# Expert choice over two halves of the tokens, three scatter accumulators, and a reordered reload in a two-layer graph and mixture-of-experts kernel

## The chip, the cores and the metric

The kernel runs on one core of a Trainium2 chip. The core has five engines that work at the same time and meet at semaphores: TensorE (PE in the profile) multiplies matrices into PSUM, VectorE (DVE) and ScalarE (ACT) work elementwise and along rows, GpSimd (POOL) does elementwise work and issues the indirect DMAs, SyncE (SP) issues the plain ones. The metric is the device time of one execution in microseconds, the median over runs.

## The reference

Two layers on 1024 tokens of width 512. Each adds a graph convolution and a linear attention to x, and then a mixture of experts. The change touches the first layer's mixture of experts and the start of the second layer:

```python
# first layer's mixture: 16 experts, each chooses its 64 best tokens
probs = softmax(einsum('gsd,de->gse', xg, gate_w))
flat_probs = probs.transpose(2, 0, 1).reshape(16, 1024)
scores, tok_idx = jax.lax.top_k(flat_probs, 64)
toks = xf[tok_idx]
h = gelu(einsum('ecd,edh->ech', toks, w1) + b1[:, None, :])
y = (einsum('ech,ehd->ecd', h, w2) + b2[:, None, :]) * scores[..., None]
routed = zeros_like(xf).at[tok_idx.reshape(-1)].add(y.reshape(-1, 512))
shared = gelu(xf @ sw1 + sb1) @ sw2 + sb2
x = x + routed + shared
# second layer starts
xn = layernorm(x)
alpha, beta = xn @ wc, xn @ wn
sums = segment_sum(beta[dst], src)         # 16384 edges
counts = segment_sum(ones, src)
x = x + alpha + sums / counts[:, None] + bias + attention(xn)
```

## The kernel before

Tokens lie as 8 tiles of 128 partitions (T = 8), widths of 512 as 4 blocks (K = 4). X holds the running sum, XN the normalised rows, XT the normalised rows transposed, PS the eight banks of PSUM. Every engine has its own list of instructions, written out by hand in the order in which it runs them; an engine that waits holds all that stands behind it in its own list. Semaphores have names: `ey_ready0` counts the pairs of experts whose outputs PE has written, `ey_done0` those that DVE has scaled, and so on; the last digit is the layer.

The expert choice. After the first layer's attention, the router's logits go through a softmax (`router_softmax`), PE transposes the probabilities to one row of 1024 for each of the 16 experts between the first and the second of four groups of the shared expert's first half, and DVE copies them twice and picks the 64 best in eight rounds, each of which finds the eight largest of the row, then their places, then overwrites them:

```python
            for r in range(CAP // 8):
                s8 = sc0[:, r * 8:(r + 1) * 8]
                step(dve.max(s8, PTW))
                settle()
                step(dve.max_index(ix0[:, r * 8:(r + 1) * 8], s8, PTW))
                settle()
                step(dve.match_replace(PTW, s8, PTW, -1.0))
                settle()
```

Meanwhile PE runs the shared expert: first half (line 1207, four groups), second half (line 1215, eight tiles), ACT evicts each tile into XN (line 792) and POOL adds it to X (line 526). When the choice is done, PE turns the places and scores into columns, DVE copies them to `ic_pair`, `sc_pair` and `ic0`, and POOL gathers the chosen tokens from `tok_scratch` in eight pairs of experts (line 534).

The routed experts. For each pair PE transposes the gathered rows (`rows_T`), multiplies with the first weights (`hidden`, line 1248), transposes the hidden rows, and multiplies with the second (`rows_out`, lines 1264 and 1269); DVE scales the result by the scores (line 1849). Weights for seven experts are loaded ahead; SP loads expert 7 and those after it as pairs come out. POOL scatters the two experts' rows of each pair with an adding indirect DMA into two accumulators in DRAM (line 542), the even expert into the one that began as X plus the shared expert's rows, the odd one into the one that began as zeros. A scatter waits until the one before it on its accumulator has landed, and DVE's scaling for a pair waits for the scatters of two pairs before.

Towards the second layer. PE counts the edges of each source by 64 matmuls with a column of ones (`edges_by_source`, line 1188); DVE reduces the largest count (line 1851); POOL casts the counts to the type for matmuls (line 554). When all scatters have landed, SP loads the two accumulators back, in quarters of two tiles, into X and XN (line 419), DVE adds them (`add_routed`, line 1584) and normalises tile by tile (`norm`, line 1566), ACT takes the square roots and evicts the transposes, and PE transposes and projects (`wn_rows`, line 1392). The first four projections follow their tiles, the other four come after the last tile's transposes:

```python
            for m in range(T):
                transposes(2, m)
                if 1 <= m <= 4:
                    wn_rows(m - 1)
            for m in range(4, T):
                wn_rows(m)
```

ACT rounds each projection to `H_hi` and DVE splits off the rest, `H_lo` (line 1877); the graph multiplication of the second layer (line 964) starts when all eight are split. POOL adds the bias to X behind each normalised tile (`bias(2, 3)`, line 511).

## Time and profile before

| what | us |
|---|---|
| three runs: median (lowest to highest) | 866.3 (861.32 to 866.75) |
| the profiled execution, its own time | 866.32 |
| its span, first to last instruction | 864.6 |
| PE busy (share of the span) | 737.0 (85%) |
| DVE busy | 427.5 (49%) |
| ACT busy | 282.4 (33%) |
| POOL busy | 173.4 (20%) |
| mean granted clock of PE | 0.918 |

The busy shares are means over the whole span; each stage has its own limit. In the rows, "L1248" is line 1248 of the kernel before, out<-in are the names of what an instruction writes and reads (buffer numbers left out, so that XT is the gathered rows too, H holds the routed experts' work, and W and later hold their weights), and the bracket is the time that the engine sat idle ahead of the instruction, with what ended it. A matmul of float32 is recorded twice (x8 for four matmuls); a granted clock of 1.00 is 2.4 GHz and 0.50 is 1.2 GHz.

### The profile page before, as it was taken

The page shows a single profiled execution, that of the slowest core. Times are in us where ns is not written, and L with a number is a line of the kernel's source. Part 1 is how long each engine was busy: PE and PEld are TensorE (multiplying, and loading weights), DVE is VectorE, ACT ScalarE, POOL GpSimd, SP SyncE. Part 2 cuts the span into 40 slices and gives each one's busy share as a digit, 9 for nine tenths or more (in the row PEclk, how much of TensorE's full clock was granted, in tenths as well). Part 3 has the DMA queues.
Part 4 walks back from the last instruction along what each step waited for, and adds up shares of the span by engine and source line. Part 5 has one row for each costly group of instructions (what it writes and reads, how often), then busy time and mean ns, then how long its engine had stood idle before and what let it go on. Part 6 is the DMA issues. An engine that isn't in the chain of part 4 may idle for free.

```text
span 864.6 us, 12463 instructions
## 1 busy us (share of the span) xinstructions
PE 737.0 (85%) x3757; PEld 475.6 (55%) x3757; DVE 427.5 (49%) x924; ACT 282.4 (33%) x717; POOL 173.4 (20%) x169
## 2 busy tenths in 40 slices
PE   4799996999999759996889899999649898788785
PEld 3333443877876324493367788888525555354332
DVE  6587786504675922159253586432684112111137
ACT  3787875215513212201222353401212332222110
POOL 1012212000031433345100000000024544233110
PEclk9899998999987969956899999999759999899898
DMA  8600000000008359772010001000899999989734
GB/s 272 205 0 0 1 0 0 1 1 1 1 1 326 122 184 346 232 238 112 1 49 3 1 0 50 1 1 1 312 404 346 406 408 404 399 318 407 317 127 173
DMA packets 51156, 133.35 MB, mean 154 GB/s; under 512 B 9466, under 2 KB 10378, under 8 KB 51104
## 3 DMA queue, kind: packets, MB, share of 16 engines
q1 hardware_dynamic: 43984, 120.06, 36.6%
q0 software_dynamic: 7120, 12.61, 5.0%
q8 instruction: 31, 0.51, 0.2%
q14 instruction: 21, 0.17, 0.1%
HBM read 120.31 MB, written 20.97 MB: 163 GB/s over the span
## 4 chain that ended last, share of the span: by engine, by line
PE 67%; DVE 13%; DMA 11%; issue 3%; SPq 2%; ACT 2%; POOL 1%; ACTq 0%; DVEq 0%; POOLq 0%
PE PS L964 15%; PE PS L931 5%; PE PS L996 5%; PE PS L1054 4%; PE PS L1056 4%; PE PS L1392 4%; DMA W<-in_L_ffn_W_dram 4%; PE PS L1322 3%; PE PS L1066 3%; PE PS L1188 3%; PE PS L1381 3%; PE PS L1085 2%; DMA later<-in_L_ffn_W_dram 2%; PE PS L1087 2%; DMA CT<-in_L_ffn_W_dram 2%
## 5 line engine op out<-in xcount | busy, mean ns | idle before, releaser
L569 POOL DMA_INDIRECT XN<-tok_scratch,rows_i x31 | 31.9, 1029 | 239.6 <-DVE rows_i L2001 224.6
L931 PE MATMUL PS<-ident,XN 128*128 128x128 f32 x274 | 51.6, 319 | 30.3 <-DVE XN L1566 22.9
L1669 DVE TENSOR_SCALAR XN<-iota_h,edge_c 128x1024 f16 x156 | 66.9, 491 | 20.4 <-PE PS L1056 16.2
L931 PEld LDWEIGHTS PS<-ident,XN 128*128 128x128 f32 x274 | 39.9, 194 | 60.8 <-issue 50.6
L1054 PE MATMUL PS<-XN,B 128*128 x156 | 60.5, 388 | 7.2 <-ACT B L694 4.0
L1056 PE MATMUL PS<-XN,B 128*128 x156 | 60.4, 387 | 0.0
L1871 DVE COPY B<-PS 128x512 f32<-128x512 f32 x31 | 21.4, 691 | 74.4 <-PE PS L1381 46.3
L635 ACT ACTIVATE sd<-mv,epsc 128x1 f32<-128x1 f32 x40 | 11.6, 291 | 125.2 <-DVE mv L1551 95.9
L577 POOL DMA_INDIRECT chosen_scratch<-B,rows_i x31 | 31.2, 1007 | 88.3 <-DVE B L1871 75.0
L511 POOL TENSOR_TENSOR X<-X,BC 128x512 f32<-128x512 f32 x16 | 22.4, 1403 | 125.0 <-DVE XN L1566 117.7
L964 PE MATMUL PS<-W_hi,XT_hi 128*128 128x512 f32 x96 | 39.1, 407 | 2.2 <-DVE later L1919 2.2
L875 ACT ACTIVATE XN<-PS,BC 128x32 f32<-128x32 f32 (+1 forms) x88 | 17.5, 304 | 67.4 <-PE PS L931 67.4
L685 ACT ACTIVATE B<-iota_h,B 128x128 bf16<-128x128 f16 x117 | 38.4, 391 | 1.3
L964 PE MATMUL PS<-W_lo,XT_hi 128*128 128x512 f32 x96 | 37.5, 391 | 0.0
L964 PE MATMUL PS<-W_hi,XT_lo 128*128 128x512 f32 x96 | 37.5, 390 | 0.0
L694 ACT ACTIVATE B<-B,onescol 128x256 bf16 x78 | 32.2, 449 | 14.4 <-PE PS L1056 14.3
L1864 DVE COPY XN<-PS 128x256 f32<-128x256 f32 x19 | 8.1, 424 | 55.3 <-PE PS L1322 55.3
L1392 PE MATMUL PS<-W,XT 128*128 128x512 f32 x64 | 32.6, 666 | 2.0 <-DVE H_lo L1877 2.0
L1054 PEld LDWEIGHTS PS<-XN,B 128*128 x156 | 15.5, 99 | 34.0 <-issue 19.9
L826 ACT ACTIVATE XN<-PS 128x512 f32<-128x512 f32 x31 | 18.8, 606 | 46.5 <-PE PS L931 46.5
L996 PE MATMUL PS<-XT_hi,W_lo 128*128 128x512 f32 x96 | 32.4, 390 | 0.9 <-issue 0.9
L1577 DVE TENSOR_TENSOR X<-X,PS 128x512 f32<-128x512 f32 x16 | 10.9, 684 | 38.0 <-PE PS L964 38.0
(388 smaller groups left out, 1667.0 us busy)
## 6 DMA issues: line engine op xcount, KB each, us to landing
later<-in_L_ffn_W_dram SPq DMA_DIRECT2D x48, 512.0 KB, 11.3
W<-in_L_ffn_W_dram SPq DMA_DIRECT2D x42, 512.0 KB, 13.8
CT<-in_L_ffn_W_dram SPq DMA_DIRECT2D x40, 512.0 KB, 15.6
later<-in_L_ffn_w_dram SPq DMA_DIRECT2D x20, 512.0 KB, 7.9
W<-in_L_ffn_w_dram SPq DMA_DIRECT2D x12, 512.0 KB, 9.9
CT<-chosen_scratch SPq DMA_DIRECT2D x8, 512.0 KB, 7.2
W<-in_L_mix_w_qkv_dram SPq DMA_DIRECT2D x3, 1024.0 KB, 11.7
X<-in_x_dram SPq DMA_DIRECT2D x4, 512.0 KB, 5.7
```

The source lines that it names most:

```text
L569: pool.indirect_dma_start(G1[u], None, toks[1], bass.IndirectOffsetOnAxis(ap=rows_i[:, 0, c:c + 1], axis=0), bounds_check=N - 1, oob_is_er ...
L577: pool.indirect_dma_start(chosen_d, bass.IndirectOffsetOnAxis(ap=rows_i[:, 1, c:c + 1], axis=0), Y1[u], None, bounds_check=2 * N - 1, oob_ ...
L685: ins = act.activation(away[:, j, :], iota_h[:, m * P:(m + 1) * P], ACT.Abs, bias=minus_dst[:, j:j + 1])
L694: act.activation(onehot_d[:, slots, :], away[:, pair, :], ACT.Relu, bias=onescol[:, 0:1], scale=-1.0).then_inc(S("onehot_d_ready"), 1)
L931: return pe.transpose(PS[0:w, bank, c0:c0 + rows], in_, ident[0:rows, 0:rows])
L964: ins = pe.matmul(PS[:, base + m % 4, 0:width], left[:, m, :], right, start=(n == 0), stop=(n == len(pairs) - 1))
L996: ins = pe.matmul(PS[:, base + i % 4, :], w, x, start=(j == 0), stop=(j == len(parts) - 1))
L1054: pe.matmul(banks[0], targets, onehot_s[:, slot, 0:512].rearrange("p a n -> p (a n)"), start=False, stop=True, skip_group_check=True)
L1056: ins = pe.matmul(banks[1], targets, onehot_s[:, slot, 512:1024].rearrange("p a n -> p (a n)"), start=False, stop=True, skip_group_check=True)
L1066: ins = pe.matmul(PS[:, 4 + m % 2, :], XT[:, k, m * P:(m + 1) * P], W[:, 3, k, :], start=(k == 0), stop=(k == K - 1))
L1392: ins = pe.matmul(PS[:, 4 + m % 4, :], XT[:, k, m * P:(m + 1) * P], W[:, 3, k, :], start=(k == 0), stop=(k == K - 1))
L1669: ins = dve.tensor_scalar(onehot_s[:, ds((v & 1) * 4 + j, 1), :], iota_h[:, :], edge_c[:, 0, ds(group * 4 + j, 1)], None, ALU.is_equal)
```

## The change

The choice runs over two halves. DVE writes the probabilities side by side for tokens 0 to 511 and 512 to 1023, PE transposes them to 32 rows of 512 in the middle of the first group of the shared expert, and DVE picks the 64 best of each half in the same eight rounds, the first of them straight from PSUM, the last without overwriting. The two sorted lists of an expert are merged: PE turns both to columns, reverses the second half's list with a matmul (`turned` is a permutation), and DVE takes at each place the larger of the two, its index with it. These matmuls stand inside the second half of the shared expert, ahead of its fourth and fifth tile. The odd experts' indices are moved to the lower partitions by one more matmul, ahead of the first gathered rows, for the scatter (`ic_odd`).

There are three accumulators: X, the shared expert's rows in XN, and zeros. Expert e scatters into number e modulo 3. POOL's eight additions are gone. The reload brings back three parts, the third into H, and DVE adds twice for each tile.

The casts of the counts move from POOL to ACT, the bias additions on POOL wait for all normalised tiles, each projection follows the next tile's transposes, and ACT's rounding and DVE's split follow each projection inside the loop over the tiles. DVE's reciprocal of the counts moves behind the first tile.

What stands in a row on PE from the first to the second half of the shared expert and on to the gathered rows (PR the probabilities, ixf and sc the indices and scores, B the buffer of the merge). Before:

```order
L1207 MATMUL PS<-XT,W 128x512 x4
L931 MATMUL PS<-ident,PR 16x128 x8
L1207 MATMUL PS<-XT,W 128x512 x12
L1215 MATMUL PS<-W,B 128x512 x16
L931 MATMUL PS<-ident,ixf 64x16
L1222 MATMUL PS<-ident,ixf 64x8
L1224 MATMUL PS<-ident,sc 64x8
```

and after, on the same engine at the same place:

```order
L1217 MATMUL PS<-XT,W 128x512 x2
L941 MATMUL PS<-ident,PR 32x128 x4
L1217 MATMUL PS<-XT,W 128x512 x14
L1236 MATMUL PS<-W,B 128x512 x6
L1226 MATMUL PS<-ident,ixf 64x16
L1226 MATMUL PS<-ident,sc 64x16
L1226 MATMUL PS<-ident,ixf 64x16
L1226 MATMUL PS<-ident,sc 64x16
L1236 MATMUL PS<-W,B 128x512 x2
L1231 MATMUL PS<-B 128x16
L1236 MATMUL PS<-W,B 128x512 x8
L1242 MATMUL PS<-B,ident 64x8
```

The transposes moved two matmuls earlier, and the work on the choice moved from behind the second half (x16) to between its tiles (x6, x2, x8).

What stands in a row on DVE from the last scaled pair to the first normalised tile of the second layer (CT the counts, X the sum). Before:

```order
L1849 TENSOR_SCALAR H<-PS,sc_pair 128x512 x2
L1851 TENSOR_REDUCE most<-CT 128x1
L1853 ISA
L1855 RECIPROCAL rcnt<-PS 128x8
L1584 TENSOR_TENSOR X<-X,XN 128x512
L1549 BN_STATS st<-X 128x6
L1551 BN_AGGR mv<-st 128x2
```

and after:

```order
L1880 TENSOR_SCALAR H<-PS,sc_pair 128x512 x2
L1882 TENSOR_REDUCE most<-CT 128x1
L1884 ISA
L1600 TENSOR_TENSOR X<-X,XN 128x512
L1600 TENSOR_TENSOR X<-X,H 128x512
L1564 BN_STATS st<-X 128x6
L1566 BN_AGGR mv<-st 128x2
```

A second addition has joined each tile, and the reciprocal, which waits for PE's edge counts, no longer stands ahead of the first addition; it follows the first tile's normalisation.

What stands in a row on PE at the end of the projections. Before:

```order
L1392 MATMUL PS<-W,XT 128x512 x4
L931 MATMUL PS<-ident,XN 128x128 x4
L1392 MATMUL PS<-W,XT 128x512 x4
L931 MATMUL PS<-ident,XN 128x128 x12
L1392 MATMUL PS<-W,XT 128x512 x16
```

and after:

```order
L1408 MATMUL PS<-W,XT 128x512 x4
L941 MATMUL PS<-ident,XN 128x128 x4
L1408 MATMUL PS<-W,XT 128x512 x4
L941 MATMUL PS<-ident,XN 128x128 x4
L1408 MATMUL PS<-W,XT 128x512 x8
```

Where the transposes of the last three tiles stood together ahead of four projections, each tile's transposes now stand ahead of one projection, and two projections close the row.

The diff, cut to what the text speaks of:

```diff
+ACCS = 3
...
-        accs = [nc.dram_tensor(f"acc{b}_scratch", (N, D), F32).ap() for b in range(2)]
+        accs = [nc.dram_tensor(f"acc{b}_scratch", (N, D), F32).ap() for b in range(ACCS)]
...
-        sc0 = sb("sc0", [E0, CAP])
-        ix0 = sb("ix0", [E0, CAP], U32)
-        ixf0 = sb("ixf0", [E0, CAP])
-        ic0 = sb("ic0", [CAP, E0], I32)
+        sc0 = sb("sc0", [2 * E0, CAP])
+        ix0 = sb("ix0", [2 * E0, CAP], U32)
+        ixf0 = sb("ixf0", [2 * E0, CAP])
+        ic_odd = sb("ic_odd", [CAP, PAIRS], I32)
...
-        PT = B1[0:E0, 2048:3072]
-        PTW = B1[0:E0, 3072:4096]
+        PTW = B1[0:2 * E0, 2048:2048 + N // 2]
+        turned = B1[:, 2560:2560 + P]
+        best = B1[:, 2688:2688 + 4 * PAIRS].rearrange("p (a h e) -> p a h e", a=2, h=2)
...
-            sp.wait_ge(*count("rows_added", T))
+            sp.wait_ge(*count("x_biased1", T))
             sp.dma_start(accs[0].rearrange("(t p) d -> p t d", p=P), X[:, :, :]).then_inc(S("acc_out"), 16)
+            sp.wait_ge(*count("rows_scaled", T))
+            sp.dma_start(accs[1].rearrange("(t p) d -> p t d", p=P), XN[:, :, :]).then_inc(S("acc_out"), 16)
...
-            for b in range(2):
-                sp.wait_ge(*count(f"scattered{b}", 16 * PAIRS))
+            for b in range(ACCS):
+                sp.wait_ge(*count(f"scattered{b}", 16 * len(range(b, E0, ACCS))))
             for q in range(T // 2):
-                for b, dst in enumerate((X, XN)):
+                for b, dst in enumerate((X, XN, H)):
...
-            for m in range(T):
-                pool.wait_ge(*count("x_biased1", m + 1))
-                pool.wait_ge(*count("rows_scaled", m + 1))
-                pool.tensor_tensor(X[:, m, :], X[:, m, :], XN[:, m, :], ALU.add).then_inc(S("rows_added"), 1)
...
-            pool.wait_ge(*count("acc_out", 32))
+            pool.wait_ge(*count("ic0_ready", 2))
+            pool.wait_ge(*count("acc_out", 16 * ACCS))
             for p in range(PAIRS):
                 pool.wait_ge(*count("ey_done0", p + 1))
                 for b in range(2):
-                    if p >= 1:
-                        pool.wait_ge(*count(f"scattered{b}", 16 * p))
-                    pool.indirect_dma_start(accs[b], bass.IndirectOffsetOnAxis(ap=ic0[:, 2 * p + b:2 * p + b + 1], axis=0),
-                                            Y0[p % 2][b * CAP:(b + 1) * CAP, :], None, compute_op=ALU.add
-                                            ).then_inc(S(f"scattered{b}"), 16)
+                    e = 2 * p + b
+                    if e >= ACCS:
+                        pool.wait_ge(*count(f"scattered{e % ACCS}", 16 * (e // ACCS)))
+                    pool.indirect_dma_start(accs[e % ACCS], bass.IndirectOffsetOnAxis(
+                        ap=(ic_odd if b else ic_pair)[0:CAP, p:p + 1], axis=0), Y0[p % 2][b * CAP:(b + 1) * CAP, :], None, compute_op=ALU.add
+                                            ).then_inc(S(f"scattered{e % ACCS}"), 16)
...
-            for m in range(T):
-                if m == 0:
-                    pool.wait_ge(*count("ey_ready0", PAIRS))
-                pool.tensor_copy(AT[:, m, :], CT[:, m, :]).then_inc(S("counts_rounded"), 1)
             pool.wait_ge(*count("biases_added", 1))
+            pool.wait_ge(*count("xn_ready2", T))
             bias(2, 3)
...
-            norm(2, 1)
-            for m in range(T):
+            act.wait_ge(*count("ey_ready0", PAIRS))
+            for m in range(T):
+                act.activation(AT[:, m, :], CT[:, m, :], ACT.Copy).then_inc(S("counts_rounded"), 1)
+
+            def round_rows(m):
                 act.wait_ge(*count("h_ready1", m + 1))
                 act.activation(H_hi[:, m, :], PS[:, 4 + m % 4, :], ACT.Copy).then_inc(S("h_rounded1"), 1)
+
+            norm(2, 1, lambda m: round_rows(m - 2) if m >= 2 else None)
+            for m in range(T - 2, T):
+                round_rows(m)
...
-                if i == 1:
-                    pe.wait_ge(*count("probs_ready0", 1))
-                    for m in range(T):
-                        ins = tr(m // 4, (m % 4) * P, PR[:, m, 0:E0], E0)
-                    ins.then_inc(S("pT_ready"), 1)
                 if i == 3:
                     pe.wait_ge(*count("logit_shifted0", 1))
                 for k in range(K):
+                    if i == 0 and k == 2:
+                        pe.wait_ge(*count("probs_ready0", 1))
+                        for m in range(T // 2):
+                            ins = tr(0, m * P, PR[:, m, E0:3 * E0], 2 * E0)
+                        ins.then_inc(S("pT_ready"), 1)
...
             for m in range(T):
+                if m == 3:
+                    pe.wait_ge(*count("top_ready", 1))
+                    for b in range(2):
+                        for a, best_of in enumerate((ixf0, sc0)):
+                            ins = pe.matmul(PS[b * CAP:(b + 1) * CAP, 1, 2 * a * PAIRS:2 * (a + 1) * PAIRS], best_of[:, :],
+                                            ident[0:2 * E0, b:2 * E0:2], start=True, stop=True, skip_group_check=True)
+                    ins.then_inc(S("scT_ready"), 1)
+                if m == 4:
+                    pe.wait_ge(*count("top_ready", 2))
+                    pe.matmul(PS[:, 2, 0:2 * PAIRS], turned, best[:, :, 1, :], start=True, stop=True,
+                              skip_group_check=True).then_inc(S("scT_ready"), 1)
                 if m >= 4:
                     pe.wait_ge(*count("rows_scaled", m - 3))
...
-            pe.wait_ge(*count("top_ready", 1))
-            tr(0, 0, ixf0[:, :], CAP)
...
             pe.wait_ge(*count("rows_scaled", T))
             pe.wait_ge(*count("ic0_ready", 1))
+            pe.matmul(PS[0:CAP, 5, 0:PAIRS], ident[:, CAP:P], chosen, start=True, stop=True,
+                      skip_group_check=True).then_inc(S("scT_ready"), 1)
...
+                if m == 3:
+                    pe.wait_ge(*count("deg_done", 2))
                 if m >= 4:
                     pe.wait_ge(*count("h_done1", m - 3))
...
                 transposes(2, m)
-                if 1 <= m <= 4:
+                if m >= 1:
                     wn_rows(m - 1)
-            for m in range(4, T):
-                wn_rows(m)
+            wn_rows(T - 1)
...
-                    dve.wait_ge(*count(f"x_in{m // 2}", 48))
-                step(dve.tensor_tensor(X[:, m, :], X[:, m, :], XN[:, m, :], ALU.add))
-                settle()
+                    dve.wait_ge(*count(f"x_in{m // 2}", 16 + 16 * ACCS))
+                for part in (XN, H):
+                    step(dve.tensor_tensor(X[:, m, :], X[:, m, :], part[:, m, :], ALU.add))
+                    settle()
...
-            both = PS[0:E0, 0:2, :].rearrange("p a b -> p (a b)")
-            step(dve.tensor_copy(PT, both))
-            step(dve.tensor_copy(PTW, both))
-            settle()
...
-                step(dve.max(s8, PTW))
-                settle()
-                step(dve.max_index(ix0[:, r * 8:(r + 1) * 8], s8, PTW))
-                settle()
-                step(dve.match_replace(PTW, s8, PTW, -1.0))
-                settle()
+                left = PTW if r else PS[0:2 * E0, 0, :]
+                step(dve.max(s8, left))
+                settle()
+                step(dve.max_index(ix0[:, r * 8:(r + 1) * 8], s8, left))
+                if r < CAP // 8 - 1:
+                    step(dve.match_replace(PTW, s8, left, -1.0))
+                settle()
...
+            dve.tensor_copy(best.rearrange("p a h e -> p (a h e)"), PS[:, 1, 0:4 * PAIRS]).then_inc(S("top_ready"), 1)
+            dve.wait_ge(*count("top_ready", 2))
+            dve.wait_ge(*count("scT_ready", 2))
+            index_b, score_b = PS[:, 2, 0:PAIRS], PS[:, 2, PAIRS:2 * PAIRS]
+            step(dve.tensor_tensor(first_half, best[:, 1, 0, :], score_b, ALU.is_ge))
+            step(dve.scalar_tensor_tensor(index_gap, best[:, 0, 0, :], -float(N // 2), index_b, ALU.add, ALU.subtract))
+            step(dve.tensor_tensor(sc_pair[:, :], best[:, 1, 0, :], score_b, ALU.max))
...
+            dve.wait_ge(*count("scT_ready", 3))
+            dve.tensor_copy(ic_odd[:, :], PS[0:CAP, 5, 0:PAIRS]).then_inc(S("ic0_ready"), 1)
...
-                    for b in range(2):
-                        dve.wait_ge(*count(f"scattered{b}", 16 * (p - 1)))
+                    for e in (2 * p - 4, 2 * p - 3):
+                        dve.wait_ge(*count(f"scattered{e % ACCS}", 16 * (e // ACCS + 1)))
...
-            norm(2, add_routed)
-
-            for m in range(T):
+            def split_rows(m):
                 dve.wait_ge(*count("h_rounded1", m + 1))
...
+            def after_tile(m):
+                if m == 0:
+                    dve.wait_ge(*count("deg_ready", T + 1))
+                    dve.reciprocal(rcnt[:, :], PS[:, 7, 0:T]).then_inc(S("deg_done"), 1)
+                if m >= 3:
+                    split_rows(m - 3)
+
+            norm(2, add_routed, after_tile)
+            for m in range(T - 3, T):
+                split_rows(m)
```

## Rows read from the trace of the kernel before

**Rows 1.** Chain of waits, 262 to 319 us: start us, us, what.

```profile
266.65 6.43 PE PS L1207 x8
...
273.99 1.21 DVE B L1814
...
307.40 0.19 DVE ixf L1827
...
309.13 1.30 POOL XT L534
...
314.22 1.13 PE PS L931 x4
...
318.46 0.62 PE PS L931 x3
```

**Rows 2.** Timeline around the choice: DVE, PE, ACT.

```profile
268.24 0.29 DVE L1806 TENSOR_TENSOR PR<-PR,pr_ 128x128 f32<-128x128 f32 x1
...
285.04 14.00 PE L1215 MATMUL PS<-W,B 128*128 128x512 f32 x32 [0.78 <-ACT B L785]
...
299.07 0.60 ACT L792 ACTIVATE XN<-PS 128x512 f32<-128x512 f32 x1 [1.12 <-PE PS L1215]
```

**Rows 3.** Timeline from the routed experts to the reload.

```profile
325.84 1.51 POOL L542 DMA_INDIRECT acc_scratch<-H,ic  x1 [6.65 <-DVE H L1849]
...
355.45 1.95 PE L1248 MATMUL PS<-later,H 128*64 128x256 f32 x16 [0.96 <-DMA later<-in_L_ffn_w_dram]
...
376.13 1.40 POOL L542 DMA_INDIRECT acc_scratch<-H,ic  x1 [0.31 <-issue]
...
384.35 7.88 POOL L554 CAST AT<-CT 128x1024 fp32r<-128x1024 f32 x8
...
379.89 0.37 SPq L419 DMA_DIRECT2D X<-acc_scratch  x1
...
369.69 8.67 DVE L1851 TENSOR_REDUCE most<-CT 128x1 f32<-128x8192 f32 x1
```

**Rows 4.** Chain of waits, 317 to 440 us.

```profile
363.71 23.53 PE PS L1188 x128
...
387.46 5.32 DVE X L1584
...
399.22 4.91 PE PS L1392 x8
404.13 0.44 PE PS L931 x4
404.57 3.43 PE PS L1392 x8
...
420.49 16.70 PE PS L1392 x32
...
439.37 1.02 PE PS L964 x2
```

**Rows 5.** Timeline of DVE, two of the reloaded rows' additions.

```profile
395.79 0.69 DVE L1584 TENSOR_TENSOR X<-X,XN 128x512 f32<-128x512 f32 x1
...
397.96 0.69 DVE L1584 TENSOR_TENSOR X<-X,XN 128x512 f32<-128x512 f32 x1
```

**Rows 6.** DVE's groups by shape, 255 to 312 us.

```profile
L1820 DVE MAX8 sc<-B 16x8 f32<-16x1024 f32 x8 | 9.7, 1216 | 0.3
```

**Rows 7.** Two stretches: busy time of each engine, granted clock, DMA share, GB/s.

```profile
336.00:350.00 14.00, 12.97 (x77) 6.78 (x78) 2.35 (x5) 4.24 (x15) 5.42 (x5) 1.00 1.05 377
396.00:404.00 8.00, 6.98 (x17) 3.70 (x18) 7.68 (x15) 1.56 (x4) 4.33 (x3) 0.62 0.00 1
```

**Rows 8.** DMA queues while the sums are reloaded, 380 to 394 us.

```profile
DMA packets 2474, 4.81 MB, mean 344 GB/s; under 512 B 128, under 2 KB 128, under 8 KB 2473
```

**Rows 9.** All transfers that write or read the accumulators, landing.

```profile
DMA to landing us min/median/max: 3.5/6.5/10.2
```

**Rows 10.** The eight reload transfers of line 419, landing.

```profile
DMA to landing us min/median/max: 4.1/7.4/10.2
```

33 lines of the change are left out of this document (18 added, 15 removed).

## The prediction

> **What bounds the kernel now.** I read three views, in this order. The chain of waits gives the engine that the end hangs on at each moment. It names PE for two thirds of the span, but not in the stretch that the change touches. From 273.99 to 309.13 us the chain is DVE's expert choice and then the gather that needs it [rows 1]. The timeline of that stretch shows who waits: PE is through the shared expert's second half at 299.04, ACT through the last eviction at 299.67, and the first gathered rows are there some 14 us later [rows 2]. The timeline after it shows the scatters running behind the routed experts: PE's pairs wait for weights by at most 0.96 us and end at 363.71, but the last scatter goes out at 376.13 and the reload at 379.89 [rows 3, 4]. That lag is covered by PE's edge counting, 23.53 us up to 387.24 [rows 4]. Then comes a gap: the first addition of reloaded rows takes 5.32 us on the chain, beside POOL's casts [rows 3, 4], where later ones take 0.69 [rows 5]; the first projection starts only at 399.22, and four of the eight projections stand behind the last normalised tile and start at 420.49 [rows 4]. So three things end last here: the choice, the reloaded first tiles, and the order of the projections.
>
> **The change, step by step.** The sum is made against the profiled execution: span 864.6 us, own time 866.32, the median of the three runs being 866.3.
>
> Step A, the choice. The router's probabilities are finished at 268.53 [rows 2], before PE is half way through its first group of the shared expert (266.65 + 6.43/2 = 269.9 [rows 1]), so the earlier transposes wait for nothing. Four instead of eight take half of the 0.91 us between that group's end, 273.08, and the copy at 273.99: DVE starts at 270.3. The two copies of 1.2 us are gone. Each search now reads 512 elements of 32 partitions instead of 1024 of 16. No row shows a search of 512; DVE's addition over 512, 0.69 [rows 5], is nearest in length, and a search of 1024 takes 1.22 [rows 6]. With 0.02 to the next issue and 0.08 for a match load, 8 x 0.71 + 8 x 0.79 + 7 x 0.79 = 17.5 us, where eight rounds took 31.0. Choice and cast end at 288.1. From above: were 1.2 us a price by the instruction, 29.6 us, a rival below.
> But PE must now serve the choice, in its own order. It comes to the new matmuls after three tiles of the second half, at 285.04 + 3 x 1.75 - 0.45 = 289.8, so DVE waits 1.7 us for PE and not the reverse. The way from the cast's end, 307.59, to the gather, 309.13, is 1.5 us now; in the new order there are 0.6 for the eight matmul records, a copy, the reversing matmul a tile later (292.3) and six short DVE operations, so indices at 293.2 and the first gather at 293.5. The first two pairs' rows took 5.1 us from there (309.13 to 314.22), so they are in at 298.6, and PE gets to them only after the shared part: 299.04 + 0.4 for the new matmuls + 0.65 for ACT's last eviction + 0.2 for the odd experts' matmul = 300.3. Of the 16 us taken from DVE some become slack. Before, 4.24 us lay between the second pair's transposes (314.22) and the first hidden transposes (318.46); PE had been idle ahead of them, and the first four transposes of 1.13 took twice those later (0.44), so I take 3.2: 300.75 + 3.2 = 303.95. **Gain 14.5**, bounds 13.4 (4.24 kept) and 14.9.
> POOL's removed additions cost nothing on the path. X leaves for its accumulator behind the weight loads, at 273, and XN at 300.3. XN's store stands on SP's queue ahead of the load of expert 7, which waits for the first pair anyway; 2 MB at the 344 to 377 GB/s of [rows 7, 8] are 6 us, so cost 0. POOL's gathers are in front of the wait for the stores, its scatters come after the first pair.
>
> Step B, three accumulators. A scatter waits for its third predecessor, not its second. Before, the two chains gave 16 scatters from 325.84 to 379.89, 6.76 us a pair, above PE's pair: 318.46 to 363.71 is 5.66. Now 7.4 to 9.7 us lie between two scatters of one accumulator (5.7 + 1.7, or twice 5.7 less 1.7, POOL's spacing), against a median landing of 6.5 [rows 9]; they keep pace. Price: in the loaded stretch the DMA share is 1.05 at 377 GB/s [rows 7], and two more scatters fall into it, 0.13 MB each, 0.35 us by bytes. **Loss 0.7**, bounds -1.0 (the longest wait vanishes) and 5.3 (R2). The last pair ends at 363.71 - 14.5 + 0.7 = 349.9, the edge count at 373.4.
>
> Step C, the reload. Last scaling done 350.7, scatters 351.5 and 353.2, landed at 359.7 with 6.5 us. The reload is 12 transfers of 512 KB. At 344 GB/s [rows 8] one takes 1.5 us; the first three, with 4.1 for the first, the shortest of [rows 10], and 1.5 for each next, are in at 366.8. DVE's reduction of the counts, 8.67 us [rows 3] from 350.7, is over by then. Two tiles, each with the period of 2.17 between two additions in [rows 5] and one more addition of 0.7, take 5.7: first tile normalised at 372.5, 0.9 us ahead of the edge count's end. DVE then waits for the count, and the second tile is normalised 0.25 + 2.9 later, 376.55. PE wants that tile's transposes (0.8) before the first projection: 377.3. From count to projection it is 3.9 us where it was 387.24 to 399.22, 12.0: **gain 8.1**. The casts that stood beside DVE's first addition are on ACT; there they end at 358 if ACT takes POOL's 7.88 us [rows 3], and at twice that still before the first square root, so cost 0.
>
> Step D, the projections. All now follow their tile without waiting for the last one. The first takes 4.91 (the granted clock is 0.62 in that stretch [rows 7], so the 1.2 GHz level for most of it), then 7 x 3.43 with six transposes of 0.44: 31.6 us, where 399.22 to 437.19 was 38.0 [rows 4]: **gain 6.4**. DVE needs 2.9 + 0.7 a tile, below PE's 3.87, so PE keeps the pace, narrowly. POOL's bias additions move behind all eight normalisations, beside the last splits on DVE. [Rows 3, 4] show one such meeting: DVE's addition was held 4.6 us beyond its 0.69 by POOL's remaining casts. I take 0, since a split takes one of its operands from PSUM, and keep 4.6 for the range. The tail of 2.18 us (437.19 to 439.37) stays.
> On this place a page of the Trainium skill, "SBUF — State Buffer", section "Who interferes with whom", says that a DVE instruction with two SBUF inputs contends with a GpSimd instruction that reads SBUF, and one with a single SBUF input doesn't. The 5.32 us agree with its first half; by its second half the splits go free and the sum is 838, by the row alone it could be 842.6.
>
> **Sum:** 14.5 - 0.7 + 8.1 + 6.4 = 28.3 us; what follows (the layer's matmuls, its routing, its weight loads) hangs on this point and moves as a block. 866.3 - 28.3 = **838.0**.
>
> **The rivals.**
> R1, the reload ends last in place of the scatter chain. For it: half as many bytes again, and 0.9 us of slack at the first tile. If the last scatter and the first tile's transfers land with the longest time of [rows 9, 10], 10.2, instead of 6.5 and 7.1: 363.4 + 10.2 + 5.7 = 379.3, 5.9 beyond the count: 844. Against it: by then the next stage's weights are nearly in.
> R2, the routed experts become bound by the DMA engines. For it: a share of 1.05 already [rows 7]. If the last five pairs run at the scatters' old 6.76 instead of 5.7: 5 x 1.06 = 5.3, so 843. Against it: PE's waits so far are under 1 us a pair.
> Beside R2 stands the Trainium skill, "DMA: Bandwidth & Descriptors", section "Issuing engines are not separate DMA queues": DMAs of all engines run on the same 16 DMA engines and interleave. By that rule, a third accumulator overlaps landing times and adds no bandwidth, which R2 prices; the share of 1.05 agrees.
> R3, the halving isn't one. If a search costs by the instruction, the choice takes 8 x 1.25 + 15 x 1.31 = 29.6 us and ends at 300.1; PE stands at its fourth tile from 289.8, and 10.3 us of step A are lost: 848. Against it: DVE's addition over 512 has little more than half the time of a search over 1024.
> R4, slower than before. Three read-modify-write scatters in flight could slow each other and the weights. Each accumulator has at most six in series, from 310.5 on. To eat the whole gain the last must land 29 us later than 359.7, at 389: (389 - 310.5)/6 = 13 us each, twice today's 6.5. At 15 us the last lands at 400.5 and the time is near 878. Against it: the longest landing, under the same weight stream, is 10.2.
>
> **How the numbers follow.** Forecast 0.61, with its own range 833 to 843 (B's vanished wait, a first projection at full clock and A's 14.9 below; the splits' 4.6 above). R1 0.18, R2 0.12, R3 0.05, R4 0.03; 0.01 is left for anything else that leaves the time unchanged. The three runs before differ by 5 us (861.32 to 866.75), which moves the lower end to 832. The range 832 to 848 takes in R1 to R3. Under 1%, 8.7 us, is about what a measurement of this kernel can't tell from no change: faster 0.95, same 0.02, slower 0.03.
>
> **What would show it.** A: searches of about 0.7 us; no wait of PE for DVE at the fourth tile of the shared expert's second half; gathered rows transposed near 300. B: the last scatter landed before 362. C: DVE's reciprocal of the counts waiting for PE, not PE for the first tile; no addition above 1 us. D: projections 3.9 us apart, with no gap after the second. I am wrong if PE waits for the choice, if DVE still waits for the reload when the edge count ends, or if the pairs stretch above 6 us.

## Result, and the profile after

The changed kernel takes **841.43 us** (median of 4 runs, 839.16 to 845.43) against 866.52 for the kernel before on the same chip: ratio 0.9724, 95% interval 0.9667 to 0.9781, faster. The profiled execution took 839.16, its span 837.0, at a mean granted clock of 0.932. Forecast were 838.0 (832 to 848).

Lines are now those of the changed kernel. Its chain of waits from the router to the routed experts (start us, us, what) stands against [rows 1]:

```profile
267.24 3.60 PE PS L1217 x4
270.84 0.85 PE PS L941 x4
...
290.46 0.34 PE PS L1226 x8
...
300.78 0.69 PE PS L941 x4
...
304.62 0.99 PE PS L941 x6
```

DVE's choice and the gather are gone from it: PE now runs through but for short waits for ACT's and DVE's evictions, and the first hidden transposes (318.46 before) start at 304.62. DVE's timeline in the same stretch, with the end of the softmax, one round of the choice, its end, and the wait for PE, against [rows 2, 6]:

```profile
268.83 0.29 DVE L1823 TENSOR_TENSOR PR<-PR,pr_ 128x128 f32<-128x128 f32 x1
271.73 0.69 DVE L1840 MAX8 sc<-PS 32x8 f32<-32x512 f32 x1 [2.61 <-PE PS L941]
...
272.53 0.68 DVE L1842 FIND_INDEX8 ix<-sc,PS 32x8 uint32<-32x512 f32 x1
...
273.19 0.67 DVE L1844 MATCH_REPLACE8 B<-sc,PS 32x512 f32<-32x512 f32 x1
...
288.33 0.18 DVE L1847 CAST ixf<-ix 32x64 f32<-32x64 uint32 x1
290.87 0.19 DVE L1849 COPY B<-PS 128x32 f32<-128x32 f32 x1 [2.36 <-PE PS L1226]
```

A search over 512 takes 0.67 to 0.69 us (1.22 over 1024), and at the end DVE waits 2.36 us for PE, not PE for DVE. The chain further on, against [rows 4]:

```profile
351.00 24.08 PE PS L1198 x128
375.09 0.21 DVE rcnt L1909
...
379.33 4.78 PE PS L1408 x8
384.12 0.44 PE PS L941 x4
384.55 3.44 PE PS L1408 x8
...
403.92 6.88 PE PS L1408 x16
...
412.98 12.05 PE PS L974 x52
```

The reload does not appear in it; yet DVE's timeline shows how narrowly. With it stand POOL's last three scatters and SP's first reload transfer, against [rows 3]:

```profile
350.38 1.40 POOL L548 DMA_INDIRECT acc_scratch<-H,ic_odd  x1 [0.30 <-issue]
352.09 1.40 POOL L548 DMA_INDIRECT acc_scratch<-H,ic_pair  x1 [0.30 <-DVE H L1880]
356.72 1.40 POOL L548 DMA_INDIRECT acc_scratch<-H,ic_odd  x1 [3.24 <-DMA acc_scratch<-H,ic_pair]
...
361.86 0.37 SPq L428 DMA_DIRECT2D X<-acc_scratch  x1
...
369.80 0.69 DVE L1600 TENSOR_TENSOR X<-X,XN 128x512 f32<-128x512 f32 x1 [9.41 <-DMA H<-acc_scratch]
...
374.49 0.55 DVE L1581 TENSOR_SCALAR XN<-X,mv,rs 128x512 f32<-128x512 f32 x1
375.09 0.21 DVE L1909 RECIPROCAL rcnt<-PS 128x8 f32<-128x8 f32 x1
```

The first tile is normalised at 375.04, the edge count ends at 375.08: a tie where the prediction had 0.9 us of slack. (In a second execution of the same kernel, run e9, the tile is there first, and DVE waits 2.06 us for the count; so the tie is that of one execution.)

One measure serves for all that follows: the **stretch** from the last router instruction on DVE (268.83) to the first matmul of the second layer's graph multiplication (412.98). It holds nearly all that the change touches: 144.15 us, and 171.13 before (439.37 - 268.24), so 26.98 gained. What lies ahead of it varies from execution to execution, by 2.7 us between two of this kernel (run e9). The stretch itself varies less, but it varies: 144.15 and 145.00 in the same two.

### The profile page after: what moved, and what is told of

Same layout as the page of the kernel before. It is cut to its first block, busy times and chain, and to the rows that moved or that the text cites. A ratio compares the mean times of both kernels' runs of the same rounds, so it can differ in the third digit from the quotient of the medians.

```text
span 837.0 us, 12460 instructions
## 1 busy us (share of the span) xinstructions
PE 730.3 (87%) x3753; PEld 472.9 (57%) x3756; DVE 412.0 (49%) x936; ACT 290.0 (35%) x725; POOL 153.7 (18%) x153
## 4 chain that ended last, share of the span: by engine, by line
PE 72%; DMA 11%; DVE 9%; issue 3%; SPq 2%; ACT 2%; POOL 0%; ACTq 0%; DVEq 0%; POOLq 0%
PE PS L974 15%; PE PS L941 5%; PE PS L1006 5%; PE PS L1064 4%; DMA W<-in_L_ffn_W_dram 4%; PE PS L1066 4%; PE PS L1408 3%; PE PS L1336 3%; PE PS L1076 3%; PE PS L1198 3%; PE PS L1395 3%; PE PS L1217 2%; PE PS L1095 2%; PE PS L1097 2%; DMA later<-in_L_ffn_W_dram 2%
## 5 line engine op out<-in xcount | busy, mean ns | idle before, releaser
L520 POOL TENSOR_TENSOR X<-X,BC 128x512 f32<-128x512 f32 x16 | 20.4, 1292 | 143.6 <-DVE XN L1581 143.6
L697 ACT ACTIVATE B<-B,onescol 128x256 bf16 x78 | 32.2, 449 | 14.4 <-PE PS L1066 14.3
L1408 PE MATMUL PS<-W,XT 128*128 128x512 f32 x64 | 30.0, 616 | 0.0
```

Source lines behind the costliest of these rows:

```text
L697: act.activation(onehot_d[:, slots, :], away[:, pair, :], ACT.Relu, bias=onescol[:, 0:1], scale=-1.0).then_inc(S("onehot_d_ready"), 1)
L1408: ins = pe.matmul(PS[:, 4 + m % 4, :], XT[:, k, m * P:(m + 1) * P], W[:, 3, k, :], start=(k == 0), stop=(k == K - 1))
```

## Experiments

All changes are made to the changed kernel. "Median" is over the runs of a batch; the stretch is that of the profiled execution.

**e1: the choice alone undone.** The searches, transposes and turning matmuls of the kernel before are put back:

```diff
-                left = PTW if r else PS[0:2 * E0, 0, :]
-                step(dve.max(s8, left))
+                step(dve.max(s8, PTW))
...
+            pe.wait_ge(*count("top_ready", 1))
+            tr(0, 0, ixf0[:, :], CAP)
```

> The changed kernel with the choice undone alone: rows of 1024 on 16 partitions, two copies ahead, the places turned after the second half; the three accumulators, the reload and the new order of projections stay. Theory: the choice's gain stands by itself and passes through undiminished. In the trace of the changed kernel the hidden transposes of the first pair came 13.8 us earlier (304.62 against 318.46), so this kernel should lie 13.5 to 14.5 us above it, near 855, with its first hidden transposes at 318 to 319 and the wait of PE for the gathered rows back at 13 to 14 us. Rival: part of what the choice saved was taken back later (the last scatter or the reload ending last); then this kernel loses less than 11 us, and is below 852.5.

Median 857.04 (10 runs), stretch 158.44: 14.3 us come back. From the softmax (269.81 here) to the first hidden transposes it is 50.15 us again (50.22 before, 35.79 changed):

```profile
319.96 0.99 PE PS L936 x6
```

Step A stands by itself.

**e12: the halving kept, its matmuls on PE moved back** behind the second half of the shared expert:

```diff
-                if m == 3:
-                    pe.wait_ge(*count("top_ready", 1))
...
+            pe.wait_ge(*count("top_ready", 1))
+            for b in range(2):
+                for a, best_of in enumerate((ixf0, sc0)):
```

> The changed kernel with the matmuls that turn and reverse the choice moved on PE from inside the second half of the shared expert (ahead of its fourth and fifth tile) to behind it; the halved choice itself stays. Theory: half of the choice's gain is the placement, since PE is through the second half only at 299 us, 10 us after DVE has chosen: the gathers go out at 301 to 302 instead of 294.1, and the first hidden transposes come 5.5 to 7 us later (304.62 in the changed kernel): stretch from the probabilities to the graph multiplication 149.5 to 151.5 us. Rival: the gathers were hidden behind the second half anyway, and only what DVE and PE save counts: then less than 3 us are lost, under 147.2.

Median 849.78, stretch 155.09: 10.9 us lost, more than either theory gave. The gather goes out 7.4 us later, at 299.76, as expected. But then PE stands idle, as the chain says, and two windows (us, busy time of PE, PEld, DVE, ACT, POOL, granted clock, DMA share, GB/s) show what that costs:

```profile
299.76 6.73 DMA XT<-tok_scratch,ic_pair
306.49 0.04 issue
306.53 2.18 PE PS L941 x8
308.71 3.64 PE PS L1260 x16
```

```profile
298.00:304.00 6.00, 0.65 (x4) 0.49 (x4) 0.92 (x8) 0.09 (x1) 3.33 (x4) 0.83 0.86 301
304.00:310.00 6.00, 3.47 (x16) 2.25 (x18) 0.00 (x0) 1.19 (x2) 3.46 (x4) 0.50 0.88 276
```

Behind the idle time PE is granted 0.50, the 1.2 GHz level, and eight transposes and the first hidden matmuls take 5.82 us, where the changed kernel had 1.23 and 1.97. Of the 10.9 us, 10.0 are there at the first hidden transposes: 7.4 of the gather and 2.6 of the low clock. So most of step A hangs on the placement: of its 14.3 us, 10.9 go if PE serves the choice late. The placement needs the halving, though: at the old pace the choice ended at 307.59, and PE was through all eight tiles at 299.04.

**e2 and e5: two accumulators instead of three**; in e5 the zeros are still stored, unread. The core of both:

```diff
-ACCS = 3
+ACCS = 2
-                for b, dst in enumerate((X, XN, H)):
+                for b, dst in enumerate((X, XN)):
-                for part in (XN, H):
+                for part in (XN,):
```

> The changed kernel with two accumulators (X, and the shared expert's rows) instead of three: no zeros stored, 8 reload transfers instead of 12, one addition a tile. Theory: with two, the scatters fall behind PE's pairs again (6.76 us a pair before, 5.8 in the changed kernel), the last goes out at 363 to 366 instead of 356.7, and the reload, not the edge count, ends last: the first tile normalised at 378 to 380 instead of 375.04. Time 844.5 to 848. Rival: the third accumulator's own traffic and additions (2 MB stored, 2 MB loaded, 0.69 us a tile) cost what it brings; then this kernel is at 840 to 842.5, and the edge count still ends at 375 with the first tile done by then.

> As the kernel with two accumulators, but the 2 MB of zeros are still stored to DRAM at the start, where no one reads them. It tells where the 4.9 us went by which two accumulators beat the changed kernel. In the profiles, 1.0 us of it lies behind the router's probabilities (143.14 us from their end to the graph multiplication, 144.15 in the changed kernel), and 3.2 us before them (265.62 against 268.83). Theory: the 3.2 us belong to the missing store of zeros, which shares the DMA engines with the first loads; then with the store back the probabilities end at 268 to 270 again and the time is 839 to 841, about 1 us under the changed kernel. Rival: the store has no part in it (the first 42 us differ by 0.4 us only; PE's granted clock in 250 to 255 us was 0.90 with two accumulators and 0.50 in the other five traces); then this kernel stays at 835.5 to 838. In both, the pairs of routed experts take 45.2 us up to the edge count, as before, not 46.4.

My theory of e2 fell: median 836.51, stretch 143.14, **shorter** than with three. In e5 837.44 and 142.76, so no part of the store of zeros shows, and that theory fell too. The scatters do fall behind as I thought, and the reload does end last, as the timeline of e5 shows:

```profile
346.25 23.91 PE L1198 MATMUL PS<-onescol,CT 128*128 128x1 f32 x128
...
358.91 1.40 POOL L548 DMA_INDIRECT acc_scratch<-H,ic_odd  x1 [0.30 <-issue]
...
367.98 0.69 DVE L1600 TENSOR_TENSOR X<-X,XN 128x512 f32<-128x512 f32 x1 [6.65 <-DMA XN<-acc_scratch]
...
371.22 0.55 DVE L1581 TENSOR_SCALAR XN<-X,mv,rs 128x512 f32<-128x512 f32 x1
```

Counted from its softmax (266.10), the last scatter goes out at 92.8 (87.9 with three) and the first addition at 101.9 (101.0), but the first tile is normalised at 105.7 (106.2): 4.9 us at the scatters have become nothing. With three, the last scatter takes 5.1 us to the reload instead of 3.7, the reload 7.9 us to the first addition instead of 5.3, with a third transfer in it, and the second additions of the first two tiles take some 1.4 more. And the routed experts' pairs, from the first hidden transposes to the edge count, take 45.2 us (46.3 with three; 46.2 to 46.6 in e1, e3, e4, e7 and e9): PE's waits for weights sum to 2.0 us here, 3.1 in the changed kernel, 2.0 before. The largest of them in the changed kernel, and the one at the same place in e2:

```profile
330.40 0.40 PE L1262 MATMUL PS<-later,H 128*64 128x256 f32 x1 [1.22 <-DMA W<-in_L_ffn_w_dram]
325.58 0.40 PE L1259 MATMUL PS<-later,H 128*64 128x256 f32 x1 [0.49 <-DMA W<-in_L_ffn_w_dram]
```

**e10: two accumulators again, beside e9, the changed kernel again** (no edit; for e10 that of e2).

> The changed kernel once more, beside the kernel with two accumulators on the same chip. So far it had a median of 841.43 and that one of 836.51, though from the router's probabilities to the graph multiplication their traces differ by 1.0 us only. Theory: some 3 us of the difference lie before the changed part, where PE's granted clock between 250 and 255 us was 0.50 in six traces and 0.88 to 1.00 in four, and so fall to an execution by chance; then this kernel's median can be anywhere from 838 to 843, and its stretch from the probabilities to the graph multiplication is again 143.5 to 145. Rival: the 3 us belong to the kernel; then its median is 840.5 to 842.5 again and that of two accumulators 4 to 6 us lower.

> The kernel with two accumulators and no zeros once more, beside the changed kernel. Theory: the third accumulator is worth nothing: what it saves in waiting for scatters (the last one goes out at 87.9 instead of 92.9 us behind the probabilities) it gives back in four more transfers of the reload, eight more additions and pairs that are 1.1 us longer; from the probabilities to the graph multiplication 142.5 to 143.5 us, 0.5 to 1.5 under the changed kernel in the same batch. In the time the two can differ by that and by 3 us of chance either way. Rival: the first comparison was luck, and the third accumulator is worth the 1 to 4 us that the waits of POOL suggest: then this kernel's stretch is over 144.5.

The changed kernel: median 838.83, stretch 145.00; two accumulators: 837.02 and 141.72, which is 3.3 us less, where I had expected 0.5 to 1.5. Not all of this belongs to the accumulators. From the softmax to the first hidden transposes both kernels do the same, and still it is 35.79 us in the first profile of the changed kernel, 35.07 in e9, and 35.08, 34.96 and 34.38 in e2, e5 and e10; PE's granted clock in the 6 us behind the softmax was 0.68 in the first profile and 0.80 in e9. From the first hidden transposes on, the stretch has 108.36 and 109.93 us left with three accumulators, and 108.06, 107.80 and 107.34 with two. So the third is ahead in no pair of these traces. But what it costs, 0.3 to 2.6 us, is hardly clear of the 1.6 between the two executions of the changed kernel, and the times of single executions overlap (837.95 to 845.43 and 831.89 to 841.26 over both batches).

```profile
372.14 0.21 DVE L1909 RECIPROCAL rcnt<-PS 128x8 f32<-128x8 f32 x1 [2.06 <-PE PS L1198]
```

In e9, as this line of DVE shows, the edge count ends last, not the first tile.

What lies ahead of the stretch differs by chance too: the router's softmax ends 2.7 us earlier in e9 than in the first profile of the very same kernel. The window 250 to 255 us, of the first profile:

```profile
250.00:255.00 5.00, 5.00 (x20) 4.32 (x19) 2.04 (x6) 0.78 (x2) 1.32 (x2) 0.50 0.00 0
```

and of e9:

```profile
250.00:255.00 5.00, 5.00 (x32) 4.64 (x31) 3.59 (x8) 0.78 (x2) 1.29 (x1) 0.86 0.00 0
```

PE is busy throughout in both, but at another granted clock (0.50 and 0.86), and gets through 20 and 32 matmuls. Of all fourteen traces seven show 0.50 there: that of before, five of eight with three accumulators and one of five with two. So chance alone can make this difference, but whether it falls as often with either number of accumulators isn't shown, and the medians are to be read with that.

**e3: the old order of the projections** (PE, and with it ACT's rounding and DVE's splits behind all tiles):

```diff
-                if m >= 1:
+                if 1 <= m <= 4:
                     wn_rows(m - 1)
-            wn_rows(T - 1)
+            for m in range(4, T):
+                wn_rows(m)
```

> The changed kernel with the old order of the projections alone: four follow their tiles, four come after the last transposes; ACT rounds and DVE splits after all tiles are normalised. Theory: in the kernel before the fifth projection waited for the first one's split, which stood behind the last normalised tile on DVE, and then ran at a low clock: 37.97 us for what takes 31.47 in the new order. That comes back whole, and with it 1.2 us of a slow start of the graph multiplication: 847.5 to 849.5, PE idle 4 to 5 us ahead of the last four projections. Rival: the gap before came from DVE being late with the normalised tiles (its first addition was held for 5.32 us, its tiles came late), which the changed kernel doesn't have; then only 2 to 3 us come back, 843.5 to 844.5.

Median 846.97, stretch 148.01: 3.9 us, between the two. The wait for the first split is back, and from the end of the fourth projection to the start of the fifth it is 4.74 us, the same as in the kernel before, as the theory says. But the last four then run at full clock, in 13.99 us:

```profile
401.86 13.99 PE PS L1408 x32
```

Two windows of e3, the gap and the first of the last four:

```profile
397.50:401.90 4.40, 1.20 (x10) 0.75 (x8) 1.59 (x4) 3.27 (x8) 2.60 (x3) 1.00 0.00 0
401.90:408.00 6.10, 6.10 (x15) 2.75 (x16) 2.29 (x4) 1.15 (x3) 6.10 (x6) 1.00 0.01 3
```

and the same place in the kernel before:

```profile
416.00:420.50 4.50, 1.30 (x11) 0.85 (x9) 1.56 (x4) 3.23 (x8) 1.26 (x1) 0.85 0.00 0
420.50:426.00 5.50, 5.50 (x7) 2.40 (x8) 1.63 (x3) 0.59 (x2) 0.00 (x0) 0.50 0.02 3
```

The same idle time in the gap (3.2 us of each window), but 0.50 behind it there and 1.00 here: four projections took 16.70 us before and 13.99 in e3. In e6 below, which has the old order too, they took 13.99 again. From the first projection to the graph multiplication e3 takes 3.4 us more than the changed kernel, and the kernel before 6.5; so the order is worth 3.4, and 2.7 of the rest are the low clock. That this was the clock of one execution, and not something in the kernel before, is likely by e3 and e6, but there is one trace of before only.

**e7: the casts of the counts back on POOL**:

```diff
-            act.wait_ge(*count("ey_ready0", PAIRS))
-            for m in range(T):
-                act.activation(AT[:, m, :], CT[:, m, :], ACT.Copy)
...
+                pool.tensor_copy(AT[:, m, :], CT[:, m, :])
```

> The changed kernel with the casts of the counts back on POOL, behind its scatters and its reduction of the largest count. Theory: the casts hold DVE's additions as they did before (5.32 us for one of 0.69): POOL gets to them at 365 to 367 and is busy until 373 to 375, DVE's first addition at 369.8 is held until then, the first tile is normalised at 378 to 380 and the first projection starts 3 to 5 us later: 844.5 to 846.5. Rival: the 5.32 us before were something else (a transfer of the reload still landing); then the first two additions stay at 0.7 to 1.4 us and the time at 840 to 842.5.

The trace decides for contention: POOL is at its casts from 362.16 to 370.04, and DVE's first addition, which reads X and XN, is held until they end, through some four casts in a row:

```profile
362.16 7.88 POOL L560 CAST AT<-CT 128x1024 fp32r<-128x1024 f32 x8
...
366.35 4.24 DVE L1600 TENSOR_TENSOR X<-X,XN 128x512 f32<-128x512 f32 x1 [8.42 <-DMA H<-acc_scratch]
370.62 0.69 DVE L1600 TENSOR_TENSOR X<-X,H 128x512 f32<-128x512 f32 x1
```

The first projection starts 2.6 us later behind the softmax, less than the 3 to 5 expected, and takes 5.33 us instead of 4.78; the stretch is 147.29, 3.1 us longer (2.3 against e9). The median, 841.73, is lower than I expected, and would fit the rival; but this profile's softmax ended 2.65 us earlier than the changed kernel's, again at another clock ahead of the stretch (1.00 in 250 to 255 us).

**e4: two loads of the next stage behind the reload**:

```diff
-            sp.dma_start(W[:, 1], qkv[:, :, 0:D])
-            sp.dma_start(W[:, 2], qkv[:, :, 2 * D:3 * D])
...
                     sp.dma_start(dst[:, 2 * q:2 * q + 2, :], rows2(accs[b], q))
+            sp.dma_start(W[:, 1], qkv[:, :, 0:D])
+            sp.dma_start(W[:, 2], qkv[:, :, 2 * D:3 * D])
```

> The changed kernel with two of the next stage's loads (1 MB each) moved on SP's queue from ahead of the reload to behind it. Theory: in the changed kernel the last scatter waited 3.24 us for its third predecessor to land while these loads were in flight, and so the reload began at 361.86 and not at 359.7; without them the last scatter goes out by 354.5, the reload begins at 358 to 360 and the first addition at 365 to 367.5. But the edge count ends at 375.07 whatever the reload does, and DVE's reciprocal and the first projection wait for it: time 840 to 842. Rival: the reload is what ends last; then its 2 to 4 us come through, 837.5 to 839.5. Second rival: the moved loads are late for the next layer's weights and it gets slower, over 843.

Median 842.42, stretch 144.71: no gain, though the last scatter's wait falls from 3.24 to 0.51 us and the first tile is normalised 3.6 us earlier behind the softmax (102.6 instead of 106.2). DVE now waits 4.32 us for PE's count at the reciprocal:

```profile
376.04 0.21 DVE L1909 RECIPROCAL rcnt<-PS 128x8 f32<-128x8 f32 x1 [4.32 <-PE PS L1198]
```

So it was these loads that held the last scatter, and it is the edge count that ends the stage: freeing one side of a tie gives nothing.

**e6: the choice alone**, with nearly all the rest as before (two accumulators, casts on POOL, reciprocal ahead of the first tile, old order of projections and bias; POOL's eight additions into X stay out).

> The halved choice alone: two accumulators (X, and the shared expert's rows, with the zeros stored unused), the casts on POOL, the reciprocal ahead of the first tile, the old order of projections and of the bias, as in the kernel before. POOL's eight additions into X stay out, since the gathers would stand behind them. Theory: the choice's 13.8 us come through by themselves, and the lag of the scatters, the held addition and the late projections are all there as before: 851 to 854; first addition held beyond 3 us by POOL's casts; from the probabilities' end to the graph multiplication 156 to 158 us (171.13 before). Rival: the parts need each other, since the shorter choice moves the pairs into the weight loads, which stand on DMA queues that keep their own time; then less than 10 us come through and the time is over 856.

Median 849.89, stretch 155.33, just under the theory's 851 to 854 and 156 to 158, but not for its reasons. The pairs took 50.3 us instead of 45.2: PE ran at a granted clock of 0.58 from 343.5 to 351.6 us, behind a wait of 2.01 us for weights (3.8 in all, with two accumulators). So the count ended at 379.54, after POOL's casts (378.36), and the first addition took 0.64 us and wasn't held. One execution; it doesn't weigh the choice.

**e8 and e11: what the runs point to, joined**, with two accumulators and with three. The loads are placed as in e4; the first projection follows the first tile's transposes; and the edge count takes a row of ones against the rounded counts:

```diff
-                if m >= 1:
-                    wn_rows(m - 1)
+                if m != 1:
+                    wn_rows(max(m - 1, 0))
...
+                        ins = pe.matmul(PS[0:2, 2 + h, :], ones_r[:, :], AT[:, k, h * 512:(h + 1) * 512],
+                                        start=(k == 0), stop=(k == T - 1))
```

> What the first runs point to, joined: two accumulators without zeros; the two loads of the next stage behind the reload; the edge count by 16 matmuls of a row of ones with the rounded counts (512 columns each) and eight transposes instead of 64 matmuls with a column of ones; and the first projection directly behind the first tile's transposes instead of behind the second tile's. Theory: with two accumulators the reload ends last (first tile normalised at 371.85 where the count ended at 369.8); with the loads out of the scatters' way it starts 3 us sooner, and the first projection needs only one tile: first projection 5 to 6 us earlier than 375.26, less up to 2 us for a lower clock after PE's longer idle time: 831 to 834. Rival: the two accumulators' scatters keep their 6.8 us a pair whatever else is loaded, and the reload starts no sooner; then only the 2.5 us of the order remain, and 834 to 836.

> The joined version (edge count by rows of ones, two loads behind the reload, first projection behind the first tile) with three accumulators instead of two. Theory: with PE's edge count out of the way the reload alone ends last, and this is where a third accumulator could show its worth: the reload starts 3 us sooner behind the probabilities (89.4 in the trace with the two loads behind the reload, against 92.6 in the joined version), but its first tile brings a third transfer and a second addition for each tile, which take 2.5 to 4 us: the stretch from the probabilities to the graph multiplication is 139 to 141 us, where two accumulators had 139.46. Rival: the sooner start comes through: 136 to 138 us, and the fastest version of all.

Medians 833.26 and 833.14 (ratio of e11 to before 0.9629, interval 0.9595 to 0.9664), both faster than the changed kernel, by 5.6 to 8.3 us against its two medians; the stretches are 139.46 and 140.40, as expected, 3.8 to 5.5 us shorter than its two. Which of the three edits brings how much of it isn't split. PE's timeline in e8:

```profile
356.03 0.65 PE L940 MATMUL PS<-ident,B 1*128 1x1 f32 x8 [1.10 <-ACT B L883]
367.65 1.09 PE L940 MATMUL PS<-ident,XN 128*128 128x128 f32 x4 [10.97 <-DVE XN L1585]
369.42 5.87 PE L1412 MATMUL PS<-W,XT 128*128 128x512 f32 x8 [0.69 <-ACT XT L639]
```

The count ends 11 us before the first tile's transposes start, the first projection comes 5.6 us earlier than in e2 (375.05), and it takes 5.87 us (4.70 there), behind 10.97 us of idle time and at a granted clock of 0.60 (367.6 to 375.3 us). Even with the reload alone ending last, three accumulators don't beat two: with three the reload starts 3.0 us earlier behind the softmax, and yet the first tile is normalised at 101.8 against 101.9; from the first hidden transposes on, the stretch is 104.48 against 104.41.

## Why the prediction was right, and where it was not

The time is in the forecast's own range, and the mechanism of three steps is as told. In the stretch 27.0 us were gained where the sum had 28.3:

- **Step A: 14.4 (forecast 14.5).** Searches of 0.69, choice and cast over at 288.51 (288.1), first hidden transposes at 304.62 (303.95, and the stretch began 0.59 later). The four transposes took 0.85 us, not half of 0.91, and a round 2.15 instead of 2.29. R3 is out by the searches, and e1 confirms the sum.
- **Step B: a loss of 1.7 (forecast 0.7).** The mis-sized term. The pairs lost 1.1 us to waits for weights, for which the 0.7 stood, and the edge count, 24.08 instead of 23.53, another 0.55 that I had not priced (24.67 in e9: executions of one kernel differ by as much). R2's mechanism fits that, at a fifth of its price. The scatters kept pace as told until the last one, which waited 3.24 us while the next stage's weights came in; the last was sent at 356.72, not 353.2, by a wait that I had not looked for and that e4 ascribes to those loads. R4 is far off: the median landings are 6.5 and 6.6 us. By the rule of the Trainium skill cited beside R2 ("DMA: Bandwidth & Descriptors", "Issuing engines are not separate DMA queues") a third accumulator adds no bandwidth; the DMA share over the pairs agrees, 0.89 with three and 0.88 to 0.89 with two.
- **Step C: 7.7 (forecast 8.1).** First addition at 369.80, not 366.8; that used up the slack, and R1's mechanism came to a tie with the count in this execution, while e9 has 2.06 us of slack. The missing 0.4 are mostly the four transposes ahead of the first projection, 1.12 us instead of 0.8. The step held because no addition was held (e7: 3.1 us of the stretch) and because the reciprocal no longer stands ahead of the first tile, which no run took back by itself. That a third accumulator was needed for it, as step C assumes by letting the reload begin at 359.7, is wrong: e2, e5 and e10 do no worse with two.
- **Step D: 6.5 (forecast 6.4).** Right in size, wrong in cause for nearly half: 3.4 us are the gap ahead of the fifth projection, in which PE waited for the last tile and the first split (e3), 2.7 a low clock behind it in the execution of before, which the prediction's sum took for the price of the old order. POOL's bias beside the splits took nothing: 0.69 each. By the rule of the Trainium skill that the prediction cites ("SBUF — State Buffer", "Who interferes with whom") they go free; this trace and the held addition of e7 agree with both halves of it.

The profiled execution gained 27.2 us of its own time. The median of 841.43 lies 2.3 above it, less than the 2.7 us by which two executions of it differ ahead of the stretch.

Undone one at a time, the choice is worth 14.3 us, the order 3.9, the casts 3.1, each by one trace on either side and so good to a microsecond or two, and the third accumulator nothing that shows. What remains of 27.0, some 6, is the clock in before's last projections (2.7) and what the reciprocal's place and the overlap of parts gave, which stays unsplit. It also stays open what decides the granted clock in 250 to 255 us.

## What to carry to other kernels

When a chain of waits is cut, ask where the engine that must answer stands in its own list: of the halved choice's 14.3 us, 10.9 hung on PE turning it between two tiles instead of after them. A buffer that lets a producer run ahead must be paid again where its parts are brought together; price the extra reload and additions against the lag that they hide, and try one buffer fewer. Where two chains end within a microsecond or two of each other, shortening one gives at most what lies between them; shorten both, or move what waits for them. Compare traces from an event just ahead of the change, not by their totals, and look where inside that stretch they part: 0.7 us of what the two accumulators seemed to gain lay ahead of the accumulators.

## What was not expected of the hardware

- One kernel, two executions: a stretch with PE busy throughout was granted 0.50 in one and 0.86 in the other, and the softmax behind it ended 2.7 us apart.
- The same gap of 4.74 us, with the same 3.2 us of idle time, was followed by 0.50 in one kernel and by 1.00 in another (16.70 and 13.99 us for the same four projections).
- 6.7 us of waiting for gathered rows cost PE some 2.6 us more afterwards, at 0.50 (e12).
- Three accumulators in place of two left the DMA share over the pairs as it was (0.89), but PE's waits for weights were 3.0 and 3.1 us in the changed kernel's two traces and 2.0 to 2.1 in e2, e5 and e10 with two. Over the other runs both overlap (2.4 in e12 to 3.9 in e11 with three, 2.5 in e8 and 3.8 in e6 with two), so the number of accumulators isn't all that sets them.
